# An earlier w1 load, the selector on GpSimd, and another order of first operations

**Profile.** One profiled execution on the slowest core, in us unless ns is written; L12 is line 12 of the kernel. 1 busy time (PEld: TensorE's weight loads), 2 busy tenths in 40 slices (PEclk: granted clock), 3 DMA queues, 4 the chain that ended last, 5 costly groups with the idle time before them and its releaser, 6 DMA issues.

```text
span 84.8 us, 2110 instructions; the slowest of 8 cores (82.3 to 84.8 us)
## 1 busy us (share of the span) xinstructions
PE 72.2 (85%) x760; PEld 60.7 (72%) x760; DVE 68.2 (80%) x213; ACT 52.1 (61%) x135; POOL 43.3 (51%) x67
## 2 busy tenths in 40 slices
PE   3866963797897989996999987999989999989970
PEld 2405632595786878895998946999979999668840
DVE  5955999999999993777995088779798988997770
ACT  3806866696689979649968010466451699956700
POOL 6671095858699969759200003582620306884800
PEclk9999999659999999999999975569999999999997
DMA  1979967100000100784100000000000000002203
GB/s 29 83 208 311 374 209 91 23 4 15 0 8 0 31 0 4 122 127 68 31 0 8 8 0 4 0 0 0 0 12 0 0 0 0 0 0 66 66 4 120
DMA packets 12678, 4.29 MB, mean 51 GB/s; under 512 B 10998, under 2 KB 11896, under 8 KB 12668
## 3 DMA queue, kind: packets, MB, share of 16 engines
q1 hardware_dynamic: 12660, 4.15, 21.4%
q10 hardware_dynamic: 8, 0.01, 0.1%
HBM read 3.07 MB, written 0.56 MB: 43 GB/s over the span
## 4 chain that ended last, share of the span: by engine, by line
PE 41%; DVE 37%; issue 9%; POOL 8%; ACT 2%; POOLq 0%; DVEq 0%; ACTq 0%
DVE xn L849 6%; DVE h_lo L875 5%; POOL rstd L1206 4%; DVE bn L826 4%; PE bank L511 4%; PE bank L547 4%; PE bank L583 3%; PE bank L340 3%; PE banks L522 3%; PE banks L535 3%; PE bank L420 3%; PE bank L421 3%; PE bank L424 3%; DVE quad_of L973 2%; DVE mv L832 2%
## 5 line engine op out<-in xcount | busy, mean ns | idle before, releaser
L1206 POOL TENSOR_TENSOR rstd<-var,mhalf 128x2 f32<-128x2 f32 x12 | 9.1, 754 | 17.6 <-DVE var L840 16.1
L1206 POOL TENSOR_TENSOR r_z<-z_ss,mhalf 128x2 f32<-128x2 f32 x4 | 2.9, 714 | 15.2 <-DVE sq L1098 10.4
L849 DVE TENSOR_SCALAR xn<-xres,mv,rstd 128x128 f32<-128x128 f32 x16 | 8.4, 564 | 1.1 <-POOL rstd L1206 0.8
L391 PE MATMUL bank<-w_wide,h 128*128 128x128 f32 x48 | 9.2, 304 | 0.0
L786 ACT ACTIVATE g<-bank 112x256 f32<-112x256 f32 x12 | 4.6, 382 | 7.0 <-PE bank L571 6.3
L361 PE MATMUL banks<-xnT_hi,w 128*128 128x256 f16 x24 | 6.9, 315 | 1.7 <-DVE xnT_lo L865 1.6
L378 PE MATMUL bank<-w,h_hi 128*128 128x128 f16 x40 | 7.2, 227 | 1.0 <-POOL h_lo L1224 0.6
L1224 POOL TENSOR_TENSOR h_lo<-h,h_hi 128x256 f16<-128x256 f32 x11 | 7.6, 694 | 0.4
L658 ACT ACTIVATE h<-banks,small_in 128x256 f32<-128x256 f32 x18 | 7.3, 478 | 0.3 <-PE banks L362 0.3
L460 PE MATMUL bank<-ones_h 128*128 128x256 f16 x29 | 6.3, 363 | 1.3 <-DVE ones_h L966 1.3
L569 PE MATMUL bank<-zT_hi,l_hi 128*112 128x256 f16 x24 | 7.2, 299 | 0.0
(11 more groups left out here) (170 smaller groups left out, 236.9 us busy)
## 6 DMA issues: line engine op xcount, KB each, us to landing
mlpw<-mlp_w SPq DMA_DIRECT2D x1, 592.0 KB, 7.5
mixw<-mix_w SPq DMA_DIRECT2D x1, 576.0 KB, 6.2
t_mat<-impulse_dram SPq DMA_DIRECT2D x4, 128.0 KB, 3.6
out<-xres SPq DMA_DIRECT2D x3, 128.0 KB, 1.8
xres<-x SPq DMA_DIRECT2D x2, 128.0 KB, 3.5
w_raw<-w1t SPq DMA_DIRECT2D x1, 256.0 KB, 4.8
w_raw<-w2t SPq DMA_DIRECT2D x1, 256.0 KB, 5.3
res_rows<-residue_rows SPq DMA_DIRECT2D x1, 256.0 KB, 5.5
```

The lines of the kernel that those rows point to most:

```text
L391: pe.matmul(o, h32[:, n % 2, f, cut], w2_wide[:, f - NH, :], start=False, stop=False)
L849: last = dve.tensor_scalar(dst[:, t, :], xres[:, tile, :], mv[:, which, tile, 0:1], rstd[:, which, tile:tile + 1], ALU.subtract, ALU.mult)
L1206: return pool.tensor_tensor(dst[:, at], src[:, at], mhalf[:, at], ALU.pow)
```

**Old kernel.**

- time, median of 3 runs: 86.66 us (86.16 to 86.67)
- profiled execution: 86.56 us; span of its slowest core (core 0) 84.8 us
- spans of the 8 cores: 82.3 to 84.8 us
- mean granted TensorE clock, core 0 / the others: 0.934 / 0.953 to 1.000
- busy share, core 0: PE 85%, DVE 80%, ACT 61%, POOL 51%
- chain that ended last, by engine: PE 41%, DVE 37%, issue 9%, POOL 8%, ACT 2%
- of it, copying the selector (quad_of): 2%

**Computes.**

```python
def _ternary(w):
    scale = jnp.maximum(jnp.mean(jnp.abs(w)), 1e-08)
    return jnp.clip(jnp.round(w / scale), -1.0, 1.0)      # forward value

x = x + 0.5 * ffn(_layernorm(x))        # ffn: gelu(x @ ternary(W1).T + b1) @ ternary(W2).T + b2
x = x + attn(_layernorm(x))             # h = sum(residues * exp(log_poles * t)); convolution with h
x = x + 0.5 * ffn(_layernorm(x))
```

**Change tried.** SyncE issues w1 directly behind the first piece of x, ahead of the small table (biases, poles, taps). GpSimd instead of VectorE copies the selector out of the identity. On TensorE the runs of unread products are 9 and 8 long instead of 8 and 5, and the first block of `ffn_up(0)` comes ahead of the column sum for w2. On ScalarE the sum of |w1| comes ahead of the decay's exponential, and the sum of |w2| behind the exponential of q. On VectorE the second norm comes ahead of w2's thresholds, and the low split of pair 1 takes the place of the state sum, which follows behind the statistics.

```diff
@@ sync
             sp.dma_start(xres[:, 0:T4, :], x[:, 0:T4, :]).then_inc(x_loaded[0], 16)
+            sp.dma_start(w1s[:], w1t).then_inc(w1_loaded, 16)
             sp.dma_start(sm[:, 0:B2_AT], smalls[:, 0:B2_AT]).then_inc(small_loaded, 16)
-            sp.dma_start(w1s[:], w1t).then_inc(w1_loaded, 16)
             sp.dma_start(xres[:, T4:half, :], x[:, T4:half, :]).then_inc(x_loaded[1], 16)
@@ tensor
             pe.wait_ge(consts, 1)
-            keep_warm(ps_x2, 8)
+            keep_warm(ps_x2, 9)
             pe.wait_ge(quad_ready, 1)
...
             ffn_transpose(0)
-            keep_warm(ps_x2, 5)
+            keep_warm(ps_x2, 8)
+            pe.wait_ge(w1_ready, 1)
+            ffn_up(0, 0)
             pe.wait_ge(abs_summed, 2)
             pe.matmul(ps_abs[1], ones_f[:], absum[:, 1:2], start=True, stop=True).then_inc(abs_total, 1)
-            pe.wait_ge(w1_ready, 1)
-            for f in range(NF):
+            for f in range(1, NF):
                 ffn_up(0, f)
             ffn_transpose(1)
@@ scalar
             clear_taps(0, 2)
+            weight_sum(0)
             act.wait_ge(small_loaded, 16)
             act.activation(decay[:], lp_state, ACT.Exp, scale=float(C)).then_inc(decay_exp, 1)
-            weight_sum(0)
             act.wait_ge(poles_spread, 1)
...
             ffn_split_hi(0)
-            weight_sum(1)
             act.wait_ge(q_args, 1)
             act.activation(q_all[:, :, :].rearrange("p m t -> p (m t)"), q_all[:, :, :].rearrange("p m t -> p (m t)"),
                            ACT.Exp).then_inc(q_exp, 1)
+            weight_sum(1)
             act.activation(warm[:, 1:2], ones_f[:, 0:1], ACT.Gelu)
@@ vector
             dve.memset(impulse[:, C:HW], 0.0)
-            dve.wait_ge(ident_ready, 1)
-            dve.tensor_copy(quad_of[:, :].rearrange("q (a c) -> q a c", a=QUADS),
-                            ident[0:QUADS, 0:QUADS].unsqueeze(2).to_broadcast([QUADS, QUADS, C])).then_inc(quad_ready, 1)
             dve.memset(v_mat[:], 0.0).then_inc(v_zeroed, 1)
...
             state_inputs()
+            ffn_norm(1)
             weights_below(w2s[:], 1)
-            ffn_norm(1)
             ternary(w2s[:], 1, w2[:, :, :].rearrange("p f d -> p (f d)"), w2_ready)
             dve.wait_ge(x_loaded[2], 16)
-            stats(FFN1, span(2), False, ffn1_stat, sum_states)
-            ffn_split_lo(1)
+            stats(FFN1, span(2), False, ffn1_stat, lambda: ffn_split_lo(1))
+            sum_states()
             impulse_rows()
@@ gpsimd
                                base=0, channel_multiplier=1).then_inc(ident_ready, 1)
+            pool.wait_ge(ident_ready, 1)
+            pool.tensor_scalar(quad_of[:, :].rearrange("q (a c) -> q a c", a=QUADS),
+                               ident[0:QUADS, 0:QUADS].unsqueeze(2).to_broadcast([QUADS, QUADS, C]), 1.0, 1.0,
+                               ALU.mult, ALU.mult).then_inc(quad_ready, 1)
             pool.memset(brow[:], 0.0).then_inc(brow_zeroed, 1)
```

**Outcome.** The kernel now needs 1.0% more time.

The change made the kernel slower: 87.54 us median against 86.65 us in the same sessions, ratio 1.0104 with a 95% interval of 1.0075 to 1.0132.

The account below looks back on a forecast made before the run. VectorE was taken to bound the first 31 us. The terms -0.45 + 0.3 - 0.4 summed to about -0.55 us, passed on to the end: 86.1 us predicted, range 85.1 to 87.0.

Parts of the forecast that it names:

- The bound: First 31 us: VectorE bounds the kernel, nearly full from about 8.5 us, once the sum of |w1| is there.
- w1 0.45 us earlier: Start of the kernel: w1 is issued 0.46 us earlier, so the first threshold comes about 0.45 us earlier.
- The selector adds nothing by itself: Ahead of the first threshold: the selector leaving VectorE removes time only before its 0.90 us idle, so no gain.
- The small table has slack: Loads at the start: the small table comes later, but its users have slack; no cost counted.
- The bare wait for the second root, +0.3 us: Second norm on VectorE: only scaling fills the inverse root's wait, leaving 0.2 to 0.5 us bare; counted +0.3 us.
- The split ahead of the state sum, -0.4 us: Tile pair 1: splitting first takes most of TensorE's 1.55 us wait, and following GELUs come earlier; counted -0.4 us.
- The way to the other side: Bare root wait and longer GpSimd-VectorE collisions cost more than w1 brings: 87.3 us; chance of over 1% slower 0.17.

**Why the prediction was wrong.**

The main cause of the slower time is the new order on VectorE, which brings the norm of the third pair of token tiles late and leaves TensorE idle 1.3 us inside its first product with w2, after which it works on at 1.2 GHz through products that it ran at 2.4 GHz before. With VectorE's two reorderings taken back and all the rest of the change kept, the ratio to before is 0.992; with them it is 1.010; put alone into the kernel before they give 1.029. Filling TensorE's idle 1.3 us with six unread products brings the changed kernel from 1.010 to 0.998, though VectorE's order stays.

- **The bound.** I said that VectorE bounds the first 31 us and its full stretch begins with w1's first threshold. That held before. After, it no longer did: VectorE waited 1.05 us on core 5 for the split behind TensorE's transposes of the fourth pair. I priced VectorE's own time and one wait of TensorE, and not what a late result does to TensorE further on.
- **w1 0.45 us earlier.** This came as forecast in the mean of eight cores: the first threshold stood at 7.15 to 7.38 us in the three profiled kernels with the old order of loads and at 6.64 to 7.07 in the five with the new one, about 0.45 us less in their means. On the profiled core it moved the other way, from 7.81 to 7.95. What the change brings without VectorE's order, 0.8% or 0.7 us, is at least of that size; which of the other edits brings it was not separated.
- **The selector adds nothing by itself.** The idle time ahead of the threshold grew from 0.90 to 2.19 us on the profiled core, as forecast: VectorE arrived earlier and waited longer. It was not run alone.
- **The small table has slack.** Its load did become a wait: GpSimd's first product from it began at 6.77 us instead of 5.53 on the profiled core. But with VectorE's order taken back and the table still late, the way from the first threshold to the next layer's first transposes took 17.33 us, as before, so nothing shows a cost of it there.
- **The bare wait for the second root, +0.3 us.** The mechanism was right, the term mis-sized. The rows that it was read from gave more than the 0.2 to 0.5 us: the scaling ended at 11.03 us and the root at 11.72. VectorE idled 0.59 us, and the ternary of w2 came about 1.0 us later behind the first threshold (5.86 against 4.85 us in the mean), since the threshold work that used to hide in the wait now followed the norm. With this half alone (the state sum put back) the kernel stood at 1.0006, without either half at 0.992: 0.9%, about 0.7 us.
- **The split ahead of the state sum, -0.4 us.** The low split of the second pair changed places with the sum over the filter's states, and I counted on TensorE getting its next product earlier. This step failed, with the wrong sign. What I priced was there: with this half alone (w2's thresholds put back ahead of the norm) the second pair's first product came 1.5 us behind its transposes, where without either half it took 2.4 (means of eight cores); in the whole change it took 2.2, as w2's thresholds then stood ahead of the split. But I wrote that VectorE "still has the state sum to do", and not where. It stood between the third statistics and the third norm: 0.68 us and its followers, longer than the 0.71 us inverse root that they were to fill. The norm began 0.7 us late and fell beside GpSimd's product with the convolution's taps, where it took 1.74 us instead of 1.05. With the state sum alone put back, the norm took 1.06 us again. In time this half alone left the kernel at 1.0029 against 0.992 without it: a loss of 1.1%, about 0.9 us, in place of the gain of 0.4.
- **What was missing.** The delay met TensorE in a stretch that it had worked through without a stop. Before the change, its blocks of 256 columns turned from 0.21 to 0.11 us apart (1.2 to 2.4 GHz) in that stretch, in time for the third pair's blocks; on core 5 these eight started over 0.77 us. After, behind a pause of 1.28 us, they still started 0.21 us apart, over 1.50 us. With six products in the pause the pace had doubled by the third pair's transposes, and from these to its first block it took 1.63 us instead of 3.04. Of the 1.8% between 0.992 and 1.010 the filled pause gives back 1.2%, though the late norm stays. As that way took 2.96 us in the kernel before, too, the products give back more than the clock alone had cost against it. With w2's thresholds put back and the pause left, the way from the third pair's transposes to the first ones of the next layer took 7.21 to 7.46 us on the four cores that ran the third pair's blocks at the fast spacing and 8.55 to 9.00 on three that ran them at the slow one, so most of the loss in this stage can come from the clock; how the 1.8% of the time divides into waiting and clock isn't settled, nor why the same pause brings the lower clock on some cores and not on others.
- **The way to the other side** that I named, the bare root and a longer run of collisions at 87.3 us, named the bare wait and the collisions. That its time nearly hit is in part luck, since TensorE's pause and clock were not in it; and I gave it too little weight (0.17 for slower by over 1%).

**What to carry to other kernels.**

An operation that is moved to fill one wait must be followed to where it lands: here it filled a 0.7 us wait with more work than that and a collision, ahead of the one operation that another engine needed next. Where an engine in order has many short waits, price a reordering by when each result that another engine waits for comes out, not by the engine's own sum. And look whether the receiving engine runs without a pause there: on TensorE a pause of 1.3 us was followed by the next blocks of 256 columns at 1.2 GHz on all eight cores of the changed kernel, though in a variant only on some cores, and six unread products in it brought 1.2%, while the same products in a stretch without a pause cost 1.1%.

**What the runs showed that I had not expected.**

- The same transfer, at the same place in the order of loads, let the sum of |w1| begin anywhere from 4.13 to 6.55 us on the eight cores of one execution after (4.61 to 6.57 before). An issue 0.46 us earlier moves the mean (5.80 to 5.35), not the latest core.
- Six unread products, put ahead of the third pair's transposes in two orders of the same work, gave -1.2% and +1.1%. In the changed kernel with them, these transposes and what follows ran at 2.4 GHz on core 5, where without them both the changed kernel and the one before still ran at 1.2 GHz.
- The granted clock in the windows didn't always tell TensorE's pace: on core 5 of the changed kernel, every window of 2 us from 14 to 24 us gives 1.00, while blocks of 256 columns started 0.21 us apart from 14.8 to 16.3 and from 21.4 to 22.9 us (1.2 GHz); on core 1 it fell to 0.50 with them. The spacing of equal blocks was the safer reading.
